# Residual bias additions spread over each head, Wk in whole slabs with two held, output projection begun one head earlier

### What does this kernel compute?

```python
q = (x @ Wq.T + bq).reshape(b, s, h, dh) * jnp.cos(rot)
k = (x @ Wk.T + bk).reshape(b, s, h, dh) * jnp.sin(rot)
v = (x @ Wv.T + bv).reshape(b, s, h, dh)
scores = einsum('bshd,bthd->bhst', q, k) / sqrt(dh) * spiral_weight[None, :, None, None]
out = einsum('bhst,bthd->bshd', softmax(scores), v).reshape(b, s, d)
x = layernorm(x + out @ Wo.T + bo)
x = layernorm(x + gelu(x @ proj1.T + proj1_bias) @ proj2.T + proj2_bias)
```

### Which lines change?

The second of the two Wk buffers lies in the last 2,048 columns of `H`, which hold the outputs of heads 14 and 15 later. The additions stand at steps 1, 8 and 10 of a head in place of 8, 9 and 10. The first Wk slab is loaded whole ahead of the first chunk of x, not in four quarters. The output projection between the steps begins at step 13 of head 14 (products 0 to 2) and ends at step 12 of head 15 (product 13); before it had steps 2 to 15 of head 15.

```diff
+        wk = [wslab[0], H[:, 63488:65536]]
...
+            load(wk[0], wkt[0], s_wk[0])
             for g in range(4):
-                load(wslab[0][:, half(g, 512)], wkt[0][:, half(g, 512)], s_wk0[g])
                 load(H[:, half(g, 2048)], xtc[g], s_x[g])
                 load(wslab[2 + g], wvc[g], s_wv[g])
             load(wslab[1], wqt[0], s_wq)
             for i in range(4, 16):
                 load(H[:, half(i, 2048)], xtc[i], s_x[i])
+            load(wk[1], wkt[1], s_wk[1])
             for h in range(16):
                 if h < 15:
-                    e.wait_ge(pe_k, 4 * (h + 1))
-                    load(wslab[0], wkt[h + 1], s_wk)
+                    if h < 14:
+                        e.wait_ge(pe_k, 4 * (h + 1))
+                        load(wk[h % 2], wkt[h + 2], s_wk[h % 2])
                     e.wait_ge(pe_q, 2 * (h + 1))
                     load(wslab[1], wqt[h + 1], s_wq)
...
-            def k_mm(c, i, b):
-                return t.matmul(bank[b], wslab[0][:, half(i, 128)], x_t(c, i),
+            def k_mm(h, c, i, b):
+                return t.matmul(bank[b], wk[h % 2][:, half(i, 128)], x_t(c, i),
...
             for g in range(4):
-                t.wait_ge(s_wk0[g], 16)
                 t.wait_ge(s_x[g], 16)
+                if g == 0:
+                    t.wait_ge(s_wk[0], 16)
...
                 if u == 0:
-                    t.wait_ge(s_wk, 16 * (h + 1))
+                    t.wait_ge(s_wk[(h + 1) % 2], 16 * ((h + 1) // 2 + 1))
...
-                    if h == 15 and tc >= 2:
-                        if tc == 2:
+                    if (h == 14 and tc >= 13) or (h == 15 and 2 <= tc < 13):
+                        if h == 14:
                             t.wait_ge(a_q, 32)
-                        wo_ready(tc - 2)
+                        d = tc - 13 if h == 14 else tc + 1
+                        wo_ready(d)
                         for c in (2, 3):
-                            wo_mm(1, tc - 2, c)
+                            wo_mm(1, d, c)
...
-                    if 0 < h < 12 and 8 <= tc <= 10 and 3 * h + tc < 43:
-                        if h == 1 and tc == 8:
+                    if 0 < h < 12 and tc in (1, 8, 10) and (h, tc) != (11, 10):
+                        if h == 1 and tc == 1:
                             v.wait_ge(s_bo, 16)
-                        add_bo(3 * h + tc - 11)
+                        add_bo(3 * h - 3 + (1, 8, 10).index(tc))
```

More of the change, by code:

```diff
@@ L178, in build @@
         s_xbo = [sem("s_xbo0"), sem("s_xbo1")]
-        s_wk0 = [sem(f"s_wk0_{i}") for i in range(4)]
-        s_wk, s_wq = sem("s_wk"), sem("s_wq")
+        s_wk = [sem("s_wk0"), sem("s_wk1")]
+        s_wq = sem("s_wq")
         s_wv = [sem(f"s_wv{i}") for i in range(4)]
@@ L430, in _ @@
             for g in range(4):
-                t.wait_ge(s_wk0[g], 16)
                 t.wait_ge(s_x[g], 16)
+                if g == 0:
+                    t.wait_ge(s_wk[0], 16)
                 for i in range(4 * g, 4 * g + 4):
-                    ins = k_mm(0, i, 0)
+                    ins = k_mm(0, 0, i, 0)
                 if g == 3:
@@ L449, in _ @@
                 for i in range(4 * g, 4 * g + 4):
-                    ins = k_mm(1, i, 6)
+                    ins = k_mm(0, 1, i, 6)
                 if g == 3:
@@ L472, in k_job @@
                         t.wait_ge(s_x[4 * c + i // 4], 16)
-                    ins = k_mm(c, i, b)
+                    ins = k_mm(0, c, i, b)
                 ins.then_inc(pe_k, 1)
@@ L521, in filler @@
                 if j < 4:
-                    ins = k_mm(j, i, b)
+                    ins = k_mm(h + 1, j, i, b)
                 elif j < 6:
```

### What did one profiled run look like?

The page is one execution under the profiler, slowest core; times in us unless marked ns, Lnnn a source line. Parts: engine busy times, 40 slices in busy tenths (PEclk is TensorE's granted clock), DMA queues, the critical chain, the costliest instruction groups (busy, mean ns, idle before and its releaser), DMA issues.

```text
span 1889.5 us, 22496 instructions; the slowest of 8 cores (1864.9 to 1889.5 us)
## 1 busy us (share of the span) xinstructions
PE 1829.6 (97%) x8512; PEld 822.8 (44%) x8512; DVE 674.6 (36%) x766; ACT 556.6 (29%) x560; POOL 149.2 (8%) x255
## 2 busy tenths in 40 slices
PE   5999999999999999998999999999999999999998
PEld 2444444444444444443444444444444444444443
DVE  1146667655666676668741000000000020120303
ACT  0155555444455555565332111111110000000002
POOL 2001000000000000001001000000000000000011
PEclk8999999999999999999999999999999999999999
DMA  9734221423225214409427454444444464454665
GB/s 153 121 63 101 51 51 40 90 46 56 62 56 95 44 37 72 67 12 201 156 112 145 78 78 78 73 74 77 78 79 67 78 136 100 93 107 81 146 137 172
DMA packets 54824, 168.28 MB, mean 89 GB/s; under 512 B 6464, under 2 KB 6976, under 8 KB 52416
## 3 DMA queue, kind: packets, MB, share of 16 engines
q0 software_dynamic: 30384, 109.07, 35.3%
q1 hardware_dynamic: 24336, 57.78, 9.6%
HBM read 248.61 MB, written 27.26 MB: 146 GB/s over the span
## 4 chain that ended last, share of the span: by engine, by line
PE 86%; DMA 8%; DVEq 2%; issue 1%; DVE 1%; ACT 1%; POOL 0%; ACTq 0%; SPq 0%; POOLq 0%
PE ps L739 22%; PE ps L712 22%; PE ps L399 11%; PE ps L407 8%; PE ps L589 5%; PE ps L542 5%; PE ps L669 4%; PE ps L403 4%; DMA xpiece<-xn 3%; DMA W<-wvc 2%; DMA xbo_scr<-xpiece 2%; PE ps L562 1%; PE ps L686 1%; DMA H<-p2n 1%; DVEq L922 1%
## 5 line engine op out<-in xcount | busy, mean ns | idle before, releaser
L739 PE MATMUL ps<-W,H 128*128 128x512 bf16 x1920 | 415.7, 379 | 0.0
L712 PE MATMUL ps<-X,W 128*128 128x512 bf16 x1920 | 414.6, 379 | 0.0
L814 ACT ACTIVATE X<-ps,neg_b 128x1024 bf16<-128x1024 f32 x256 | 284.7, 1113 | 307.8 <-PE ps L589 298.4
L974 DVE TENSOR_TENSOR X<-X 128x1024 f32<-128x1024 f32 x224 | 274.4, 1225 | 186.8 <-ACT X L814 173.5
L712 PEld LDWEIGHTS ps<-X,W 128*128 128x128 bf16 x1920 | 187.9, 98 | 226.5
L739 PEld LDWEIGHTS ps<-W,H 128*128 128x128 bf16 x1920 | 187.8, 98 | 226.6
L407 PE MATMUL ps<-W,H 128*128 128x512 bf16 x1024 | 263.3, 392 | 20.0 <-DVE H L915 14.0
L399 PE MATMUL ps<-H,W 128*128 128x512 bf16 x1024 | 257.6, 381 | 15.0 <-DMA H<-xtc 13.8
L1037 DVE TENSOR_TENSOR X<-ps,bo_bc 128x512 f32<-128x512 f32 x24 | 16.4, 685 | 686.1 <-PE ps L739 685.7
L865 ACT ACTIVATE H<-ps,b_sb 128x1024 bf16<-128x1024 f32 x64 | 71.3, 1114 | 353.3 <-PE ps L712 347.5
L407 PEld LDWEIGHTS ps<-W,H 128*128 128x128 bf16 x1024 | 101.2, 102 | 149.7 <-issue 44.6
(11 more groups left out here) (98 smaller groups left out, 898.5 us busy)
## 6 DMA issues: line engine op xcount, KB each, us to landing
W<-p1t POOLq DMA_DIRECT2D x64, 512.0 KB, 5.7
W<-p2n POOLq DMA_DIRECT2D x60, 512.0 KB, 6.0
H<-xtc POOLq DMA_DIRECT2D x16, 512.0 KB, 45.8
W<-wvc POOLq DMA_DIRECT2D x16, 512.0 KB, 10.3
W<-wqt POOLq DMA_DIRECT2D x16, 512.0 KB, 7.2
xpiece<-xn SPq DMA_DIRECT2D x32, 256.0 KB, 3.9
xbo_scr<-xpiece SPq DMA_DIRECT2D x32, 256.0 KB, 4.2
H<-xbo_scr SPq DMA_DIRECT2D x8, 1024.0 KB, 5.4
```

The source lines that it names most:

```text
L712: ins = t.matmul(bank[b0 + c], wslab[ring(ho)][:, half(i, 128)], X[:, i * 1024 + c * 512:i * 1024 + (c + 1) * 512], start=(i == 0), stop=( ...
L739: ins = t.matmul(bank[s], hid[k][:, half(s, 128)], w[:, half(i, 512)], start=(k == 0), stop=(k == 63))
L814: a.activation(out=pbuf[n % 3], in_=pair[turn(h, tc) % 2], func=AF.Exp, bias=neg_b[:, h:h + 1]).then_inc(a_exp, 1)
L974: v.tensor_add(acc, acc, pbuf[n % 3]).then_inc(d_acc, 1)
```

### How long did it take before?

| | before |
|---|---|
| median of 3 runs | 1885.91 us |
| lowest of the 3 | 1884.7 us |
| profiled execution's own time | 1891.15 us |
| its span on the slowest core (core 1) | 1889.5 us |
| shortest span (core 6) | 1864.9 us |
| median span of cores 0 to 3, of cores 4 to 7 | 1885.4 us, 1870.0 us |
| mean granted TensorE clock of core 1, of core 6 | 0.989, 0.995 |
| PE, DVE, ACT busy on core 1 | 97%, 36%, 30% |
| first matmul of core 1, end of the 80 matmuls of the first four chunks | 9.32 us, 44.88 us |
| matmuls of 180 to 680 us and of 680 to 780 us, core 1 | 2206, 472 |
| weight loads of the same stretches, core 6 | 2298, 472 |

### Faster or slower?

The kernel now needs 1.5% less time.

The changed kernel takes 1855.26 us (median of 4 runs, 1854.86 to 1856.72), against 1885.31 us for the kernel before beside it; the ratio is 0.9847, 95% interval 0.9828 to 0.9866.

What follows compares the result with a forecast made beforehand. It took TensorE to bound the heads: moved additions take 28 to 33 us off core 1, the start 0, two Wk slabs nothing, the output projection about 1 us; slowest core near 1857 us, range 1849 to 1872.

Steps and rivals of the forecast that it cites:

- the turn of the residual's buffers: Heads: the third bias addition waits 5.00 us for its buffer's store and reload, delaying V copies and TensorE.
- The size of that term, 28 to 33 us on core 1: Heads, 180 to 680 us: 154 missing matmuls at 0.212 us, about 33 us; moving the additions takes away 28 to 33.
- The prediction's terms (14.0, about 6 and 10 us): Heads, core 1: TensorE waits 14.0 us for V copies, 6.2 for norm selection (most goes); the lower clock costs 10.
- From one core to the slowest core: Whole kernel: core 6, shortest at 1864.9 us, lacks 13 us and would end near 1852, the slowest core near 1857.
- The start, taken as 0, give or take 2: Start: whole Wk slab delays the first matmul about 3 us, but transfers set the same end; 0, give or take 2.
- Holding two Wk slabs removes no wait: Wk slab loads: a second slab held gains nothing, since no wait for Wk stands in the profile rows used.
- The output projection, about 1 us: Heads 14 and 15: six output matmuls, 1.3 us, fill a wait at step 13 and leave head 15; about 1 us gained.
- the parts that the sum had at about 1 us: Outside the additions: start 0, give or take 2; two Wk slabs no wait removed; output projection about 1 us gained.
- The way to the other side: Whole kernel: later start costs 3 us and the clock sinks as often without stops; about 1884 us; slower given 0.02.

### Why was the prediction right, and which terms were off?

**The main cause: the turn of the residual's buffers.** Three bias additions at steps 8, 9 and 10 used two buffers, and a buffer came back only 9.2 us after its addition had been made (store, then load), while VectorE was ready for the next one 4.2 us after the store went out (head 4). VectorE waited about 5 us in each of ten heads, the V copies queued behind it, and TensorE with them. With the additions alone at steps 1, 8 and 10, where a buffer is used again nine steps later at the earliest and not two, the kernel took 1863.96 us, ratio 0.9854 (0.9812 to 0.9897); by the means it went from 1886.5 to 1864.0 us, 22.5 us of the 29 to 31 that the whole change brings (to 1855.5, from 1884.3 beside it or from these 1886.5). With the additions left at 8, 9 and 10 and four buffers in place of two, the two executions behind the ratio took 1863.86 and 1864.71 us, ratio 0.9856 (0.9785 to 0.9927). So it is the distance between two uses of a buffer that counts, and the step at which the additions stand does not. This was the step that the prediction rested on, and it held.

**The size of that term, 28 to 33 us on core 1: right.** It was taken from matmuls missing in 500 us, 154 of them at 0.212 us. After the change the same stretch of core 1 holds 150 more, which is 31.8 us. The waits alone (14.0 us for V copies and 4.6 us for the norm selection in that stretch) would have given 18.6. Most of the rest is the clock, which stood at 0.98 of full over the stretch and is 1.00 now: that is 10 us of 500. After the stop of head 4, with two idle times of 1.37 and 0.55 us, five matmuls took 2.23 us in place of 1.24. The prediction's terms (14.0, about 6 and 10 us) make 30 of its 33, and some 3 us are in no wait and in no reading of the clock. The Trainium skill (TensorE: Matmul & The Clock Gate, Part 1) gives two levels, 1.2 and 2.4 GHz, and 426.7 ns from start to start of 512-column matmuls at the lower one. The trace agrees: the weight loads after the stop start at 341.05, 341.47 and 341.90 us, 0.43 us apart, at a granted clock of 0.60 and 0.55.

**From one core to the slowest core.** The prediction expected the cores that stopped less to gain less, and core 6, at 1864.9 us, to end near 1852; it ended at 1848.5. Core 1 went from 1889.5 to 1847.2 us. The mean of the eight cores at the start of the remaining output projection went from 894.2 to 873.1 us with the additions alone, by 21.1 us, and to 864.4 us with the whole change. The metric takes the core that stopped most, so it gained more than the mean: 29 to 31 us, where the mean span of the eight cores over the executions went from 1874.3 us before to 1857.5 with the additions alone and 1850.2 with the whole change, by 24.1 us. The profiled execution before stopped more than most (mean span 1878.0 us), so the 21.1 us are at the high end.

**The start, taken as 0, give or take 2: mis-sized.** The prediction had the whole Wk slab delay the first matmul by about 3 us and leave the end of the phase where it was. The delay came (11.73 us after, 9.32 before on core 1; 12.2 and 10.8 in the mean of the cores). The claim that the transfers set the end of the phase and so nothing changes was wrong. By 45 us the cores had done 108.5 weight loads in the mean, before 83.5; against the kernel with the additions alone, 82.6, that is 26 matmuls or 5.6 us. With only the first slab whole and ahead of x the count is the same 108.5; with its quarters kept but all ahead of x, 100.8. Equal bytes did not mean an equal end: on core 1 the last V chunk was waited for until 39.58 us before and 34.82 us after, and its 16 matmuls then took 5.30 and 3.61 us, at a granted clock of 0.68 and 1.00. The clock over the first 45 us was 0.89 before on this core and 1.00 after, and over the eight cores 0.91 and 0.98 in the mean; TensorE started later and then had less to wait for. By an estimate from these readings, 0.06 of 45 us, the clock is at most about 3 of the 5.6 us. Why the order moves the chunk's landing is not settled.

**"Holding two Wk slabs removes no wait": wrong.** The kernel before waited for the Wk slab of head 1 on every core, once, 1.0 to 3.4 us. The rows that the prediction went by held only the largest waits. With the second slab none waits; with one slab and the whole first load all eight still did.

**The output projection, about 1 us: the size was right, the wait was not.** The prediction had the six matmuls fill the wait of 2.1 us at step 13 of head 14. That wait, with its twin in head 13, is 4.2 us on every core before and after, since in TensorE's program the six matmuls stand behind it. They shorten three waits behind it instead (1.03, 0.94 and 0.49 us to 0.60, 0.36 and nothing listed). From head 14's norm sums to the rest of the projection it is 51.5 us before on most cores and 51.0 to 51.3 after. The mean was 52.4 us with the additions alone, since on five of the eight cores the clock then fell after these waits (0.66 over 3 us on core 1) and the stage took 52.9; with the whole change it is 51.1 and the clock falls there on none. That the fuller steps keep the clock up is argued from this, not shown by itself.

**The parts together.** Up to the rest of the output projection the whole change is 8.7 us ahead of the additions alone (873.1 against 864.4). The start makes 5.6 of them, head 1's slab 2.1 and the projection 1.3, together 9.0. From there to the end the changed kernel takes 1.9 us longer than the kernel before in the mean (985.8 against 983.9); 1.4 us of this stand in TensorE's wait for a chunk of the second FFN weights, 1.8 us in the mean after and 0.4 before. Why it comes later is not known.

So the predicted 1857 us lies 2 us above the measured 1855 with some luck. The additions took 22.5 us off the metric, less than the 28 to 33 worked out for core 1, and the parts that the sum had at about 1 us took 8.5. Core 1, for which it was worked out, ended at 1847.2 us, 10 us lower: the start, 30 matmuls more by 45 us, and head 1's slab are 7.6 us of that. The slowest core of the profile is now core 4, which had stopped little and gained 13.6 us (1867.2 to 1853.6).

**The way to the other side** was that the clock sinks as often without the stops. It does not: with the additions alone it reads 1.00 from 180 to 680 us on all eight cores. Nor did the later start cost time: more was done by 45 us, not less.

### What carries over to other kernels?

Where a small side job shares two buffers with a store and a load between its uses, compare the distance in time between two uses of one buffer with the round trip, here 4.3 + 4.9 us; if the engine that does the job also feeds the main engine, space the uses or add buffers, before looking at how busy it is (VectorE was at 36%). Cost a stop by the work that is missing from a stretch against an undisturbed one, since it holds both the idle time and the clock that is lost after it. When a part of a sum is a wait that work shall fill, check that the work stands ahead of that wait in its engine's program. And read the small waits to the end of the list before writing that there are none.

### What did the runs show that was not expected?

- Short stops can cost nearly twice their length. After idle times of 1.37 and 0.55 us, with four matmuls of 512 columns between them, the granted clock read 0.60 and 0.55 for 4 us, and 31.8 us (150 matmuls) were missing from 500 us of core 1 where the waits listed make 18.6 us. On core 7, whose clock read 1.00 over the 500 us, 69 weight loads or 14.6 us were missing with 11.3 us idle.
- The stops also made the time uncertain. Timed beside each other, the 15 runs of the kernel before lay between 1878.73 and 1898.22 us, the four with the additions alone between 1863.27 and 1865.29 us.
- A later first matmul came with an earlier end of the phase. On core 1, with the same bytes in another order, it started 4.4 us later and the 16 matmuls of the last V chunk ended 4.5 us earlier (40.4 against 44.9 us).
- The piece's load took 3.9 us and its store 4.2 us in the median (256 KB each) in the kernel before. The Trainium skill (DMA: Bandwidth & Descriptors, Anatomy of one DMA) fits 2.0 us plus the bytes over 436,000 for transfers that GpSimd issues, by which 256 KB would take an estimated 2.6 us; SyncE issued these, and the trace has the longer times.
